# The decay matrix of a head pair as 16 matmuls of 32 rows in place of 8 of 64 rows

## What was changed

Each of the 8 decay products of a pair (64 columns of weights, which are 64 rows of the result) is split in two products with 32 columns of weights each. The moving operand is the same for both: 128 columns of `RM`. In the order of issue the 16 products go over the row groups 0 to 31, 32 to 63, 64 to 95, 96 to 127 and round again. Operands, tiles, waits and the result stay as they were. `RS[e]` is [73, 8, 64] bfloat16, `RM[e]` is [73, 8, 128].

```diff
                 out_t = psT.rearrange("p (h s l) -> p s h l", h=2, l=Q)
                 for sub in range(NSUB):
-                    for half in range(2):
-                        c8 = sub * 2 + half
-                        i = mm(out_t[half * Q:(half + 1) * Q, sub], RS[e][:, c8, :],
+                    for r in range(4):
+                        c8, rows = sub * 2 + r // 2, slice(r % 2 * 32, r % 2 * 32 + 32)
+                        i = mm(out_t[r * 32:(r + 1) * 32, sub], RS[e][:, c8, rows],
                                RM[e][:, c8, :].rearrange("r (h l) -> r h l", h=2), start=True, stop=True)
                 i.then_inc(b_pe.sem, 1)
```

## The program it belongs to

```python
def _segsum(x):
    cs = jnp.cumsum(x, -1)
    seg = cs[..., :, None] - cs[..., None, :]
    return jnp.where(tril, seg, -1000000000.0)

x = x + attn(layernorm(x))
x = x + ffn(layernorm(x))        # block-quantised x and weights, bias

# in attn:
xBCzA = u @ W_in.T               # 256 -> 256 + 2*32*64 + 256 + 32
xBC = causal_conv4(xBC) + conv_b # x, Bm, Cm
dt = softplus(A_log); Adt = -dt
A_cum = cumsum(Adt in chunks)
Lmat = exp(_segsum(Ac))
Y_diag = einsum('bclhn,bcshn,bhcls,bcshp->bclhp', Cc, Bc, Lmat, Xc)
states = einsum('bclhn,bhcl,bclhp->bchpn', Bc, exp(A_cum[..., -1:] - A_cum), Xc)
# scan over the chunks: S = S * exp(A_cum[..., -1]) + states, prevs = S before
Y_off = einsum('bclhn,bchpn,bhcl->bclhp', Cc, prevs, exp(A_cum))
y = (Y_diag + Y_off + D * x) * silu(z + z_bias) @ W_out.T
```

## Baseline

| what | value |
|---|---|
| median of three runs | 1757.67 us (1757.02 to 1758.33) |
| the profiled execution's own time, its span | 1756.96 us, 1755.0 us |
| TensorE matmuls: busy, share of the span | 1622.3 us, 92% |
| VectorE, ScalarE, GpSimd: share of the span | 79%, 76%, 70% |
| mean granted TensorE clock | 0.977 |
| chain that ended last, shares of lines L1485, L1526 | 23%, 3% |
| states, L1515: records, mean of one | 8192, 199 ns |
| decays, L1526: records, mean of one | 2048, 225 ns |
| outputs, L1553 and L1558: records, mean of one | 4096, 226 ns and 4096, 220 ns |
| transposes of B, L1468: records, mean of one | 1024, 278 ns |

### One profiled run, no edit

One profiled execution on the slowest core, in us unless ns is written; L12 is line 12 of the kernel. 1 busy time (PEld: TensorE's weight loads), 2 busy tenths in 40 slices (PEclk: granted clock), 3 DMA queues, 4 the chain that ended last, 5 costly groups with the idle time before them and its releaser, 6 DMA issues.

```text
span 1755.0 us, 83211 instructions
## 1 busy us (share of the span) xinstructions
PE 1622.3 (92%) x36130; PEld 1339.1 (76%) x36130; DVE 1381.4 (79%) x2632; ACT 1330.5 (76%) x2398; POOL 1230.3 (70%) x1226
## 2 busy tenths in 40 slices
PE   3797999999999999999999999999999999999983
PEld 2676878878787887878788787878878787887762
DVE  4677778788787878878787887878788787878776
ACT  5876878787887878787787878878787887877760
POOL 2455577877777787777778777777877767787751
PEclk8899999999999999999999999999999999999995
DMA  7000212112031211203130120313112031211211
GB/s 172 21 22 20 81 24 86 28 34 83 20 89 30 74 40 36 82 21 88 30 87 26 40 78 20 89 31 86 27 35 83 20 88 30 65 37 43 63 53 41
DMA packets 174123, 93.10 MB, mean 53 GB/s; under 512 B 78530, under 2 KB 169538, under 8 KB 173762
## 3 DMA queue, kind: packets, MB, share of 16 engines
q1 hardware_dynamic: 172498, 87.41, 18.1%
q10 hardware_dynamic: 1264, 0.38, 0.1%
HBM read 51.56 MB, written 36.18 MB: 50 GB/s over the span
## 4 chain that ended last, share of the span: by engine, by line
PE 48%; POOL 19%; DVE 13%; ACT 10%; issue 9%; DMA 1%; SPq 0%; ACTq 0%; POOLq 0%; DVEq 0%
PE ps L1485 23%; POOL BB L892 6%; PE ps L1468 5%; PE ps L1538 5%; POOL CC L892 4%; PE ps L1515 3%; PE ps L1526 3%; DVE TAP L560 3%; POOL XW L908 3%; PE ps L1553 3%; ACT TAP L1178 3%; PE ps L1625 2%; PE ps L1558 2%; ACT BB L1170 2%; POOL XQ L1005 1%
## 5 line engine op out<-in xcount | busy, mean ns | idle before, releaser
L1485 PE MATMUL ps<-UT,WALL 128*128 128x260 f16 (+1 forms) x6912 | 863.7, 274 | 39.5 <-DVE TAP L560 37.0
L1485 PEld LDWEIGHTS ps<-UT,WALL 128*128 128x128 f16 x6912 | 648.4, 98 | 161.6 <-DVE TAP L560 52.0
L892 POOL TENSOR_TENSOR BB<-BB,TAP 128x512 f32<-128x512 f32 x256 | 326.6, 1276 | 269.4 <-DVE TAP L560 263.4
L560 DVE SCALAR_TENSOR_TENSOR TAP<-ps,PAR,TAP 128x512 f32<-128x512 f32 x544 | 403.9, 742 | 0.0
L892 POOL TENSOR_TENSOR CC<-CC,TAP 128x512 f32<-128x512 f32 x256 | 326.4, 1275 | 100.3 <-DVE TAP L560 99.9
L1170 ACT ACTIVATE BB<-ps,PAR 128x512 f32<-128x512 f32 x256 | 198.9, 777 | 234.0 <-PE ps L1485 234.0
L1178 ACT ACTIVATE TAP<-ps,PAR 128x512 f32<-128x512 f32 x544 | 372.1, 684 | 0.0
L557 DVE SCALAR_TENSOR_TENSOR CC<-ps,PAR,CC 128x512 f32<-128x512 f32 x256 | 191.9, 750 | 147.5 <-ACT TAP L1178 146.9
L557 DVE SCALAR_TENSOR_TENSOR BB<-ps,PAR,BB 128x512 f32<-128x512 f32 x256 | 191.9, 749 | 91.6 <-ACT TAP L1178 85.0
L1170 ACT ACTIVATE CC<-ps,PAR 128x512 f32<-128x512 f32 x256 | 200.6, 784 | 38.8 <-PE ps L1485 36.8
L1538 PEld LDWEIGHTS ps<-CC,BB 64*64 64x64 f32 x8192 | 145.6, 134 | 70.9 <-issue 70.9
(11 more groups left out here) (168 smaller groups left out, 2137.0 us busy)
## 6 DMA issues: line engine op xcount, KB each, us to landing
yo_d<-YSB SPq DMA_DIRECT2D x256, 64.0 KB
LNU<-in_L_attn_u SPq DMA_DIRECT2D x16, 512.0 KB
yd_d<-YSB SPq DMA_DIRECT2D x256, 32.0 KB
EU<-ecs_d SPq DMA_DIRECT2D x32, 256.0 KB
YDO<-yo_d SPq DMA_DIRECT2D x128, 64.0 KB
EU<-in_L_attn_u SPq DMA_DIRECT2D x16, 512.0 KB, 4.5
out<-XRB SPq DMA_DIRECT2D x32, 256.0 KB, 2.2
YDO<-yd_d SPq DMA_DIRECT2D x30, 256.0 KB
```

The lines of the kernel that those rows point to most:

```text
L560: v_.scalar_tensor_tensor(t, tap(src, 1), par[:, 1:2], t, ALU.mult, ALU.add).then_inc(f_dve.sem, 1)
L892: g_.tensor_tensor(dst, dst, TAP[tile][:, :], ALU.add).then_inc(f_pool.sem, 1)
L1485: i = mm(dst, w[:, k, wp, :], utp[:, k, up, cols], start=n == 0, stop=n == KT * len(PARTS) - 1, skip_group_check=quadrant)
```

## Expected

TensorE was taken to bound the stretch; seams saving 0.08 + 0.11 - 0.02 = 0.17 us a pair give 44 us for 256 pairs, two thirds counted as 29 us, so 1729 us, 8 times in 10 between 1708 and 1762 us.

## Measured

The kernel needs nearly the same time, 0.35% less.

The changed kernel takes 1752.43 us, median of ten runs (1747.34 to 1757.68), against 1758.2 us for the kernel before (1755.77 to 1760.08). The ratio is 0.9965, 95% interval 0.9952 to 0.9979: faster by about 6 us, outside the interval's noise, but a fifth of what was forecast. The profiled execution has a span of 1752.9 us, at the same granted clock (0.977).

What follows compares the result with a forecast made beforehand.

Steps and rivals of the forecast that it cites:

- The seams: TensorE, states to decays and decays to outputs: both fall to about 0.05 us, saving 0.17 us a pair net, 44 us.
- The streaming: Decays on TensorE: streaming unchanged; 16 products on four groups take 0.20 us first to last start, against 0.185 us before.
- The route to a slower kernel: Seams belong to waits, streams crowd: 0.39 us to last start, up to 53 us more, 1810 us; slower chance 0.15.
- The loop: ScalarE, VectorE, GpSimd share the chain, 48% of it TensorE's; two thirds of 44 us reach the end: 29 us.
- The instruction stream: Decays on TensorE: going from 8 to 16 products a pair was charged only about 0.02 us, by their spacing.

Runs made afterwards that it cites:

- 8 wide products: Changed kernel's narrow weights, but 8 products of 32 rows and 256 moving columns instead of 16; 1729.64 us against 1758.73 us for the kernel before, ratio 0.9838.

## Afterwards

### Why the prediction was wrong

The forecast was 1729 us, 29 us faster, between 1708 and 1762; measured were 1752.43 us, 6 us faster. The direction holds and the time lies in the wide range, but the gain is a fifth of the forecast.

The main cause of the outcome: the change takes 53 us off TensorE, and two costs of nearly equal size give it back. TensorE pauses because its longer instruction stream runs dry (25 us more inside its other groups), and it waits longer for ScalarE, VectorE and GpSimd, mostly for the convolution (26 us more between groups; the profile's three main wait rows for the convolution grew by 18.5 us). Together they give the difference between the two profiled executions, 2 us: -53 + 25 + 26.

- **The seams: right, and a little too small.** The prediction took some 0.1 us at each change of the width of the weights, and 0.17 us a pair for the two seams beside the decays, 44 us. Measured, the seam from the states to the decays fell from 0.126 to 0.012 us and the one to the outputs from 0.149 to 0.033 us, with the same semaphore waits in both kernels; the decays and their seams fell from 115.3 to 62.5 us, so 53 us. It is the width and not the number of products: 16 products at 64 columns kept seams of 0.126 us on both sides, and 8 products of 32 columns had one of 0.012 us ahead of them. The Trainium skill, "TensorEngine Tiling (Array Packing)", Key Properties, says that changing the tiling mode drains TensorE; the trace agrees, by about 0.1 us a change beyond the streaming.
- **The streaming: right.** The forecast had 0.20 us from the first to the last decay start for 16 products on four groups of columns of the array; it is 0.194 us, and 0.195 us with 8 products on two halves, so the four streams did not crowd each other. The route to a slower kernel that the prediction named, 0.39 us at the old spacing, did not occur.
- **The loop: mis-sized.** The prediction let two thirds of the gain through to the end and gave the rest to the loop over ScalarE, VectorE and GpSimd. In the kernel with 8 products of 32 rows and twice the columns (half of the decays are other values), which saves 58 us on TensorE and has next to none of the pauses, 29 us reached the end: half. That the loop takes the other half was shown by shortening it: with three of the four taps of the convolution on half of their columns, the same kernel gained 49.7 us over its base, and the rest that goes to waits fell from 33.0 to 7.1 us.
- **The instruction stream: the step that failed.** The prediction counted the 8 further products of a pair by their streaming alone, at 0.02 us, and took the 4096 further records (2048 matmuls and as many weight loads) as free. The changed kernel has 24 pauses of over 0.3 us inside groups of matmuls, 27.9 us together, against 3 before, 3.5 us; 23 of them end 1.21 to 1.72 us after the end of a packet of the instruction queue. 22 of them, 25.1 us (before: 2, 1.6 us), end at one and the same place of a run of 256 TensorE instructions, which is what one packet holds. With 8 products of twice the columns in place of 16 all pauses fell to 6 and the kernel to 1729.64 us, nearly the forecast time, though by a larger gain and a smaller share than the forecast had. With the further records alone (64 columns of weights as before, each product split in two of 64 moving columns) there were 16 pauses, 15.6 us together, and the kernel was 16.5 us slower than before. About half of that is pauses (11.5 us inside other groups less 4.1 us of waits that they replaced), the other 8.8 us the slower spacing of 16 products on two halves of the array.

The further records cost the changed kernel 17 to 20 us in the end: between it and the kernel with 8 products of twice the columns lie 22.8 us in the medians (1752.43 - 1729.64) and 25.0 us in the profiled executions, of which 5.4 us are the shape of the decays (62.5 against 57.1). That is less than the 25 us of pauses, as the waits for the other engines are 7 us shorter where there are pauses. With the shortened convolution 17.0 us lie between the two, 3.5 us of them the shape.

The Trainium skill, "Runtime: NRT & Kernel Launch", Terms, describes an instruction memory for each engine that is refilled in 16 KiB blocks; the trace agrees in the size, 16.4 KB a packet on the instruction queue, and 16 packets for 4096 records. That the stream runs dry is shown by where the pauses end, whole packets of instructions apart, and by the count over all kernels: the four with 287 packets have 0 to 5 pauses at that place, the three with 303 packets 15 to 22. From 80 us on TensorE reaches that place a median of 2.9 us after its packet has landed, against 3.4 us before, so the margin is small in both kernels. Why a given packet came late is not shown: the trace has its transfer, about 1.1 us, but not the moment at which it was asked for. The changed kernel with the shortened convolution had only 10.1 us of pauses in the execution profiled.

### What to carry to other kernels

Small matmuls in a row should have weights of one tile width: each change of width cost 0.1 us here, whatever was waited for. Count records as well as streaming when a product is split: on a TensorE that is busy with short products, the further records cost 17 to 20 us here, of 53 us that the seams gave, so look for the narrow shape that needs no more products. And before crediting a saving on an engine with over 90% busy, look at who else is in the chain: here 58 us saved on TensorE by 8 products of 32 columns, with hardly a pause, came out as 29 us, and the waits for the other engines took the rest.

### What was not expected of the hardware

- TensorE stopped in the middle of a group with no semaphore to wait for, with up to 2.6 us from the start of one matmul to the next; these stops end some 1.4 us after an instruction packet has landed, and 22 of 24 at the same place of a run of 256 instructions.
- A product over 73 rows with 32 columns of weights, one over 128 rows with 16 columns and one over 128 rows with 32 columns follow one another with seams of 0.012 to 0.033 us: bfloat16 against float32 and 73 against 128 rows made no seam, 64 against 32 columns did.
- The time of the changed kernel spreads more: 10.3 us over ten runs, against 4.3 us before. The kernel with 8 wide products spreads 3.5 us over four runs.
